# A compressed interaction network: two VectorE-split units per cross layer, deeper lookups, a second rot buffer

**Profile.** One profiled execution on the slowest core, in us unless ns is written; L12 is line 12 of the kernel. 1 busy time (PEld: TensorE's weight loads), 2 busy tenths in 40 slices (PEclk: granted clock), 3 DMA queues, 4 the chain that ended last, 5 costly groups with the idle time before them and its releaser, 6 DMA issues.

```text
span 521.7 us, 4539 instructions
## 1 busy us (share of the span) xinstructions
PE 487.6 (93%) x1476; PEld 278.4 (53%) x1476; DVE 407.0 (78%) x378; ACT 242.6 (46%) x304; POOL 387.2 (74%) x246
## 2 busy tenths in 40 slices
PE   0277899999999999999999999999999999999998
PEld 0034465555555565655555565656555555555452
DVE  1245899979897998989797989889897979796700
ACT  2233545545455456554454555465544545553402
POOL 6715888979788878889797888888897878555610
PEclk9989999999999999999999999999999999999799
DMA  7697979595969889695959698895959796991000
GB/s 220 168 230 187 225 199 270 157 263 148 245 148 243 194 219 227 188 230 162 222 135 258 158 248 183 209 225 163 235 139 237 181 255 149 238 220 56 1 0 0
DMA packets 28345, 96.96 MB, mean 186 GB/s; under 512 B 6433, under 2 KB 11777, under 8 KB 20130
## 3 DMA queue, kind: packets, MB, share of 16 engines
q1 hardware_dynamic: 24226, 95.63, 73.8%
q0 software_dynamic: 4096, 1.06, 1.8%
HBM read 95.09 MB, written 1.57 MB: 185 GB/s over the span
## 4 chain that ended last, share of the span: by engine, by line
PE 81%; DMA 6%; POOL 5%; DVE 3%; issue 3%; ACT 1%; SPq 0%; DVEq 0%
PE y L478 37%; PE y L468 11%; PE y L457 10%; PE y L455 10%; PE y L441 8%; POOL gathered L282 4%; DMA x_rows<-gathered 2%; DMA gathered<-table,idx 2%; DMA rot<-x_rows 2%; PE h L536 1%; PE z_psum L512 1%; DVE z_whole L347 1%; DVE z_plain L347 1%; PE z_psum L505 1%; PE z_psum L531 1%
## 5 line engine op out<-in xcount | busy, mean ns | idle before, releaser
L298 POOL TENSOR_TENSOR z_low<-z_whole,z_high 128x1024 fp32r<-128x1024 f32 x97 | 228.7, 2387 | 49.1 <-ACT z_high L551 48.9
L478 PE MATMUL y<-z_plain,w_plain 128*128 128x512 f32 x512 | 241.9, 595 | 2.8 <-DVE z_plain L347 2.8
L347 DVE TENSOR_TENSOR z_plain<-xrep,h 128x1024 f32<-128x1024 f32 x128 | 155.3, 1213 | 35.0 <-ACT h L548 32.7
L551 ACT ACTIVATE z_high<-z_whole 128x1024 fp32r<-128x1024 f32 x97 | 102.4, 1055 | 137.8 <-DVE z_whole L347 137.8
L282 POOL DMA_INDIRECT gathered<-table,idx x128 | 131.8, 1029 | 36.9 <-issue 36.6
L478 PEld LDWEIGHTS y<-z_plain,w_plain 128*128 128x128 f32 x512 | 96.8, 189 | 80.1 <-issue 69.9
L455 PE MATMUL y<-z_high,w_high 128*128 128x512 f32 x256 | 126.1, 493 | 1.7 <-ACT z_high L551 1.7
L347 DVE TENSOR_TENSOR z_whole<-xrep,h 128x1024 f32<-128x1024 f32 x97 | 117.5, 1213 | 0.0
L457 PE MATMUL y<-z_high,w_low 128*128 128x512 f32 x256 | 100.8, 394 | 0.0
L468 PE MATMUL y<-z_low,w_high 128*128 128x512 f32 x256 | 96.5, 478 | 0.2 <-POOL z_low L298 0.2
L441 PE MATMUL y<-z_plain,w_sb 128*128 128x512 f32 x128 | 61.8, 625 | 26.4 <-DVE z_plain L340 26.4
(11 more groups left out here) (30 smaller groups left out, 130.9 us busy)
## 6 DMA issues: line engine op xcount, KB each, us to landing
xrep<-x_rows SPq DMA_DIRECT2D x128, 512.0 KB, 14.3
rot<-x_rows SPq DMA_DIRECT2D x32, 512.0 KB, 5.8
rot<-x_rows SPq DMA_DIRECT2D x16, 256.0 KB, 3.1
gathered<-table,idx POOLq DMA_INDIRECT x128, 8.5
rest_rot<-x_rows SPq DMA_DIRECT2D x16, 128.0 KB, 2.2
z_whole<-w SPq DMA_DIRECT2D x2, 512.0 KB, 5.5
w_plain<-w SPq DMA_DIRECT2D x2, 512.0 KB, 6.4
x_rows<-gathered SPq DMA_DIRECT2D x16, 64.0 KB, 1.5
```

The source lines that it names most:

```text
L298: nc.gpsimd.tensor_tensor(out=z_low[:, no % SPLIT_RING, :, :], in0=z_whole[:, whole_no[layer, c, k] % WHOLE_RING, :, :], in1=z_high[:, no ...
L347: return nc.vector.tensor_tensor(out=to, in0=xrep[:, c % 2, UNIT * k:UNIT * (k + 1), :], in1=h[layer - 1][:].unsqueeze(1).to_broadcast([P, ...
L478: last = nc.tensor.matmul(y_of(layer, c)[:], w_plain[layer][:, j, t, :], z_plain[:, no % PLAIN_RING, t, :], start=k + t == 0, stop=False)
L551: return nc.scalar.activation(dst, src, ACT.Copy)
```

**Old kernel.**

| | before |
|---|---|
| median of 3 runs (lowest to highest) | 521.91 us (519.9 to 524.18) |
| profiled execution, own time | 524.66 us |
| its span | 521.7 us |
| PE busy | 487.6 us (93%) |
| DVE busy | 407.0 us (78%) |
| POOL busy | 387.2 us (74%) |
| ACT busy | 242.6 us (46%) |
| mean granted TensorE clock | 0.99 |

**Computes.**

```python
e = jnp.stack([tbl_0[ids[:, 0]], ..., tbl_31[ids[:, 31]]], axis=1)
for i in range(3):
    z = (x0[:, :, None, :] * h[:, None, :, :]).reshape(B, F * G, E)
    y = jax.nn.relu(jnp.einsum('oc,bce->boe', Ws[i], z) + bs[i][None, :, None])
    x_keep, h = (y[:, :half, :], y[:, half:, :])   # last layer: both are y
    xs.append(x_keep)
z = jnp.sum(jnp.concatenate(xs, axis=1), axis=2)
h = jnp.concatenate([z, dense_ctx], axis=1)
h = jnp.maximum(h @ W_top1 + b_top1, 0.0)
h = jnp.maximum(h @ W_top2 + b_top2, 0.0)
y = h @ W_top3
```

**Change tried.** Unit 4 of both cross layers is split by VectorE too. The lookups have three buffers and run three chunks ahead. The rotated rows have two buffers, and SyncE loads the next chunk's ahead of this chunk's repeated rows. ScalarE's evacuation of layer 0 is spread between the high parts of layer 2. Three small tensors move into a part of xrep that is free at the end.

```diff
-KINDS = "PSPSPSDP"
+KINDS = "PSPSDSDP"
...
+GATHER_RING = 3
+ROT_RING = 2
...
-            for c in range(chunks):
-                store_x0(c)
-                load_rot(c)
-                load_xrep(c)
+            store_x0(0)
+            load_rot(0)
+            load_xrep(0)
+            store_x0(1)
+            load_rot(1)
+            for c in range(1, chunks):
+                if c + 1 < chunks:
+                    store_x0(c + 1)
+                    load_rot(c + 1)
+                load_xrep(c)
...
-            for c in range(2):
+            for c in range(GATHER_RING - 1):
                 for q in range(LOOKUPS):
                     gather(c, q)
             make_rest_low(0)
+            for q in range(LOOKUPS):
+                gather(GATHER_RING - 1, q)
             for c in range(chunks):
                 make_lows(1, c)
                 if c + 1 < chunks:
                     make_rest_low(c + 1)
-                if c + 2 < chunks:
+                if c + GATHER_RING < chunks:
                     for q in range(LOOKUPS):
-                        gather(c + 2, q)
+                        gather(c + GATHER_RING, q)
                 make_lows(2, c)
...
                 for j, k in enumerate(SPLIT_UNITS):
                     make_high(2, c, k)
-                    if j == 1 and c + 1 < chunks:
-                        evacuate(0, c + 1)
+                    if c + 1 < chunks:
+                        if j == 1:
+                            evacuate_h(0, c + 1, 1)
+                        elif j == 2:
+                            evacuate_h(0, c + 1, 0)
+                        elif j == 3:
+                            evacuate_kept(0, c + 1)
```

More of the change, by code:

```diff
@@ L107, in cin_tower @@
         idx = sb("idx", [P, chunks, LOOKUPS], I32)
-        gathered = sb("gathered", [P, 2, LOOKUPS * EMB])
-        rot = sb("rot", [P, PAIR_TILES + 1, COLS])
-        rest_rot = sb("rest_rot", [FIELDS, 2, COLS])
+        gathered = sb("gathered", [P, GATHER_RING, LOOKUPS * EMB])
+        rot = sb("rot", [P, ROT_RING, PAIR_TILES + 1, COLS])
+        rest_rot = sb("rest_rot", [FIELDS, ROT_RING, 2, COLS])
         xrep = sb("xrep", [P, 2, CROSS_TILES, COLS])
@@ L134, in cin_tower @@
         top3_sb = sb("top3_sb", [P, tiles2])
-        out_sb = sb("out_sb", [1, batch])
-        dense_sb = sb("dense_sb", [EMB, batch])
-        top1d_sb = sb("top1d_sb", [EMB, hidden1])
         staging = z_whole[:].rearrange("p r u n -> p (r u n)")[:, 0:2 * SPLITS * UNIT * P]
@@ L147, in cin_tower @@
         top2_sb = spare[:, 2 * hidden1:2 * hidden1 + tiles1 * hidden2].rearrange("p (t n) -> p t n", t=tiles1)
+        of_top = 2 * hidden1 + tiles1 * hidden2
+        top1d_sb = spare[0:EMB, of_top:of_top + hidden1]
+        dense_sb = spare[0:EMB, of_top + hidden1:of_top + hidden1 + batch]
+        out_sb = spare[0:1, of_top + hidden1 + batch:of_top + hidden1 + 2 * batch]
         hid1 = z_plain[:].rearrange("p r u n -> p (r u) n")[:, 0:tiles1, 0:batch]
@@ L172, in cin_tower @@
         idx_ready = sem("idx_ready")
[L173 to L176, removed]
+        rows_gathered = [sem(f"rows_gathered_{u}") for u in "abc"]
+        x0_stored = [sem(f"x0_stored_{u}") for u in "abc"]
+        rest_loaded = [sem(f"rest_loaded_{u}") for u in "ab"]
+        rot_loaded = [[sem(f"rot_loaded_{u}{k}") for k in range(UNITS0)] for u in "ab"]
         xrep_loaded = [[sem(f"xrep_loaded_{'ab'[u]}{q}") for q in range(XREP_PARTS)] for u in range(2)]
@@ L216, in _ @@
                 sp.dma_start(w_plain[layer][:], w[:, 0:PLAINS]).then_inc(w_loaded[layer], 16)
-            sp.dma_start(dense_sb[:], dense).then_inc(dense_loaded, 16)
-            sp.dma_start(top1d_sb[:], top1[2 * P:2 * P + EMB, :]).then_inc(dense_loaded, 16)
             def store_x0(c):
-                u = c % 2
-                sp.wait_ge(rows_gathered[u], 16 * LOOKUPS * (c // 2 + 1))
+                u = c % GATHER_RING
+                sp.wait_ge(rows_gathered[u], 16 * LOOKUPS * (c // GATHER_RING + 1))
                 rows = x0_dram[c].rearrange("f (s n) -> (f s) n", s=QUARTER)
@@ L227, in load_rot @@
             def load_rot(c):
[L228 to L231, removed]
+                u = c % ROT_RING
+                sp.wait_ge(x0_stored[c % GATHER_RING], 32 * (c // GATHER_RING + 1))
+                if c >= ROT_RING:
+                    sp.wait_ge(rest_made, c - ROT_RING + 1)
+                    sp.wait_ge(plain_made, plain_no[0, c - ROT_RING, UNITS0 - 1] + 1)
                 at = x0_dram[c]
@@ L236, in window @@
                                    ap=[[COLS * step, count] for step, count in dims] + [[1, COLS]])
-                sp.dma_start(rest_rot[:], window(0, (1, FIELDS), (FIELDS // 2, 2))).then_inc(rest_loaded, 16)
-                sp.dma_start(rot[:, 0, :], window(0, (1, FIELDS), (0, QUARTER))).then_inc(rot_loaded[0], 16)
+                sp.dma_start(rest_rot[:, u, :, :], window(0, (1, FIELDS), (FIELDS // 2, 2))).then_inc(rest_loaded[u], 16)
+                sp.dma_start(rot[:, u, 0, :], window(0, (1, FIELDS), (0, QUARTER))).then_inc(rot_loaded[u][0], 16)
                 for k in range(UNITS0):
-                    sp.dma_start(rot[:, 1 + UNIT * k:1 + UNIT * (k + 1), :],
+                    sp.dma_start(rot[:, u, 1 + UNIT * k:1 + UNIT * (k + 1), :],
                                  window(UNIT * k, (1, FIELDS), (PAIR_TILES, QUARTER), (1, UNIT))
-                                 ).then_inc(rot_loaded[k], 16)
+                                 ).then_inc(rot_loaded[u][k], 16)
             def load_xrep(c):
@@ L269, in _ @@
             sp.wait_ge(split_made, splits_to[2, chunks - 2])
+            sp.dma_start(dense_sb, dense).then_inc(dense_loaded, 16)
+            sp.dma_start(top1d_sb, top1[2 * P:2 * P + EMB, :]).then_inc(dense_loaded, 16)
             sp.dma_start(top1_sb, top1[0:2 * P, :].rearrange("(t p) n -> p t n", t=2)).then_inc(top_loaded, 16)
@@ L272, in _ @@
             sp.wait_ge(score_ready, 1)
-            sp.dma_start(out, out_sb[:]).then_inc(out_stored, 16)
+            sp.dma_start(out, out_sb).then_inc(out_stored, 16)
             sp.wait_ge(out_stored, 16)
@@ L278, in gather @@
             def gather(c, q):
-                u = c % 2
-                if q == 0 and c >= 2:
-                    pool.wait_ge(x0_stored[u], 32 * (c // 2))
+                u = c % GATHER_RING
+                if q == 0 and c >= GATHER_RING:
+                    pool.wait_ge(x0_stored[u], 32 * (c // GATHER_RING))
                 nc.gpsimd.indirect_dma_start(
@@ L326, in make_rest @@
             def make_rest(c):
-                dve.wait_ge(rest_loaded, 16 * (c + 1))
+                u = c % ROT_RING
+                dve.wait_ge(rest_loaded[u], 16 * (c // ROT_RING + 1))
                 if c:
@@ L330, in make_rest @@
                     dve.wait_ge(rest_high, 3 * c)
-                nc.vector.tensor_tensor(out=rest_whole[:], in0=rest_rot[:, 1, :],
-                                        in1=rest_rot[:, 0, :], op=ALU.mult).then_inc(rest_made, 1)
+                nc.vector.tensor_tensor(out=rest_whole[:], in0=rest_rot[:, u, 1, :],
+                                        in1=rest_rot[:, u, 0, :], op=ALU.mult).then_inc(rest_made, 1)
             def make_layer0(c):
+                u = c % ROT_RING
                 for k in range(UNITS0):
                     no = plain_no[0, c, k]
-                    dve.wait_ge(rot_loaded[k], (32 if k == 0 else 16) * (c + 1))
+                    dve.wait_ge(rot_loaded[u][k], (32 if k == 0 else 16) * (c // ROT_RING + 1))
                     if no >= PLAIN_RING:
@@ L341, in make_layer0 @@
                         out=z_plain[:, no % PLAIN_RING, :, :],
-                        in0=rot[:, 1 + UNIT * k:1 + UNIT * (k + 1), :],
-                        in1=rot[:, 0:1, :].to_broadcast([P, UNIT, COLS]),
+                        in0=rot[:, u, 1 + UNIT * k:1 + UNIT * (k + 1), :],
+                        in1=rot[:, u, 0:1, :].to_broadcast([P, UNIT, COLS]),
                         op=ALU.mult).then_inc(plain_made, 1)
@@ L428, in _ @@
             dve.wait_ge(score_acc, 1)
-            nc.vector.tensor_copy(out_sb[:], y[0][0:1, 0:batch]).then_inc(score_ready, 1)
+            nc.vector.tensor_copy(out_sb, y[0][0:1, 0:batch]).then_inc(score_ready, 1)
         @block.tensor
@@ L504, in top_dense @@
                 for t in range(tiles1):
-                    nc.tensor.matmul(mlp[t][:, 0:batch], top1d_sb[:, P * t:P * (t + 1)], dense_sb[:],
+                    nc.tensor.matmul(mlp[t][:, 0:batch], top1d_sb[:, P * t:P * (t + 1)], dense_sb,
                                      start=True, stop=False)
@@ L571, in make_rest_high, with evacuate_h @@
                                rest_whole[:]).then_inc(rest_high, 1)
-            def evacuate(layer, c):
+            def evacuate_h(layer, c, side):
                 acc = y_of(layer, c)
@@ L578, in evacuate, with evacuate_kept @@
                     act.wait_ge(split_used, splits_to[1, c])
[L579 to L582, removed]
```

(16 more changed lines are left out.)

**Estimate beforehand.** The prediction took TensorE to bound the kernel's middle before, and GpSimd's late low part to set rounds afterwards. Twelve rounds with lookups at +2.5 us gave +30 us, the rest gave back about 1: 551 us, range 536 to 560.

**Effect.** New time over old: 1.0492, so slower.

The changed kernel took 549.07 us (median of 4 runs), the kernel before 523.04 us beside it: 1.0492 times as long, 95% interval 1.0445 to 1.0539.

What follows compares the result with a forecast made beforehand.

Steps and rivals of the forecast that it cites:

- the chain that delays the low part: GpSimd, layer 2: the rest product gates its rounding, eight lookups and the first low part; slack before TensorE wants it 0.2 us.
- TensorE bounds the middle of the kernel before: Middle of the kernel: one chunk runs from layer 0 to layer 0 in 28.50 us, with no gap in TensorE's chain.
- the split takes 0.66 us a round off its work: TensorE, cross layers: a split unit costs 1.39 us, a plain one 1.72; 0.33 saved twice a chunk, about 10.5 over 16.
- two more subtractions push the rest product back: VectorE: about 1.2 us a chunk ahead of the rest product, moving its start from 22.44 to about 24.7 us after layer 0.
- the round becomes 41.2 - 9.9 = 31.3 us: Rounds with lookups: low part done at 41.2, wanted 9.9 into the next round; 31.0 with a quicker rest part, +2.5 each.
- the split evacuation can be left out: ScalarE's split layer-0 evacuation, like the rot buffers, touches no wait of the chain through the lookups; no time was given it.
- the sum: Whole kernel: 12 rounds with lookups at +2.5 us, so +30 us; the rest give back about 1; 551 us predicted.
- the deeper lookups and the rot buffers stretch a steady round: Steady rounds: deeper lookups leave GpSimd's order within a round alone; the rot buffers touch no wait of this chain.
- The rival: GpSimd gets through earlier, TensorE stays the bound, 10.5 us come through, for 511 us; faster by over 1% had chance 0.20.

**Why the prediction came out near the time, and where its steps failed.**

The kernel was forecast at 551 us and took 549. The direction was right, and so was the chain that delays the low part, but three steps were wrong, and the closeness of the number is luck: the errors offset each other.

**Main cause.** A round is the time from one layer 0 on TensorE to the next. The second VectorE-split unit makes TensorE wait in two places of layer 2, and each of them alone uses up more than the 0.7 us a round that the split saves it. One is GpSimd's first low part, behind eight lookups that start only after VectorE's rest product (the one for the rest of layer 0). The other is ScalarE's high parts, behind pieces of the layer-0 evacuation. The split loses even alone: on the kernel before, with nothing else changed, it took 1.0318 (1.0254 to 1.0383) of the time. In the changed kernel with SyncE's old order, both in place gave rounds of 30.29 us, the lookups cut in two (four of the eight behind the lows of layer 2) 29.07, the evacuation moved behind the high parts 29.33, and both 27.88; the last kernel took 0.9753 (0.9681 to 0.9825) of the time before. The other loss is one at the start, where SyncE asks for repeated rows 7.8 us later than before: with SyncE's order alone put back the changed kernel took 540.0 us, not 549.1.

**That TensorE bounds the middle of the kernel before, and that the split takes 0.66 us a round off its work: right.** It was 28.61 us a round before and 27.88 us where both waits were taken away. In the changed kernel none of it is seen.

**That two more subtractions push the rest product back, and through it the lookups and the first low part: right.** The product was forecast at 24.7 us after TensorE's layer 0 and the low part at 41.2; the trace after has 24.87 and 41.25. With unit 4 of both layers not split and all other parts of the change kept, rounds went back to 28.69.

**That the round becomes 41.2 - 9.9 = 31.3 us: wrong, and the step that failed worst.** The forecast took the 41.2 us from a layer 0 to the low part, less the 9.9 us after which the next round wants it, as the length of every round with lookups. But the low part that comes late belongs to the next round, so the chain spans two: 41.3 us to the low product, then 18.0 to the end of that round, hence 59.3 us for two, 29.6 for one. A round of 31.3 us would be the long one of a pair whose other round has no wait at all and takes 27.9. The trace after shows this as rounds in pairs, a short one and a long one: 120.27 to 179.61 is 59.34. The pair from 240.49 to 301.37 has 60.88, because TensorE's clock fell in it. The windows of that short round, that long one, and a long one without the fall (columns: stretch, length, busy time of PE, PEld, DVE, ACT and POOL, granted clock, DMA share, GB/s):

```profile
240.49:269.55 29.06, 28.56 (x95) 17.29 (x94) 26.85 (x25) 16.47 (x20) 22.55 (x13) 1.00 0.81 194
269.55:301.37 31.82, 29.84 (x95) 18.51 (x94) 26.95 (x25) 16.57 (x20) 26.37 (x18) 0.95 0.80 194
149.33:179.61 30.28, 28.31 (x95) 17.29 (x94) 26.85 (x25) 16.46 (x20) 25.36 (x16) 1.00 0.80 201
```

So the steady rounds grew by 1.4 us each, not 2.5, about 16 us in place of 30. Three of the eleven rounds had such a fall of the clock (granted 0.95), about 4.5 of the 16 us; the chain by itself gave 1.0 us a round.

**That the split evacuation can be left out, because it touches no wait of this chain: wrong.** Of the chain through the lookups it was nearly true; but between five high parts it makes a wait of its own. In the changed kernel a round without a wait for the low part still took 29.06, 1.2 over its matmuls, and with the order of loads put back and the lookups cut in two every round was 29.07. Moving the evacuation behind the high parts there took 20 us off, 529.0 to 509.1. The trace of before hid this. With four high parts a layer ScalarE was early enough: TensorE's high products waited for it 1.7 us in all and their weight loads 8.0, where after they waited 6.3 and 27.8. With the evacuation spread but unit 4 not split, rounds were 28.69, so it takes the fifth high part as well.

TensorE keeps its order, so a late high part also holds what is ready behind it: the last plain unit's product was made at 252.33 and multiplied at 254.41. The Trainium skill says of matmuls, in "TensorE: Matmul & The Clock Gate", section "The mechanism", that they are "strict FIFO, no reordering"; the trace agrees.

**That the sum has no term for the order of loads: an omission of about 9 us.** The prediction weighed only whether the deeper lookups and the rot buffers stretch a steady round. SyncE now asks for chunk 1's repeated rows behind the store and the rot load of chunk 2, at 54.66 us and not 46.87. VectorE waited four times for them, 6.2 us in all, its rest product came late, TensorE stood 3.67 us for the low part in the round after, and the two rounds from the layer 0 of chunk 1 on took 68.0 us, 9.1 longer than before. With only SyncE's old order put back they took 60.6. With the new order kept and half of the lookups moved behind the lows of layer 2 they took 62.9, so over half of this loss goes through the lookups too.

These misses offset each other: 14 us too much in the rounds, though the clock, which the sum had no term for, added 4.5 to what was measured, and 9 us too little at the start. The rival, that GpSimd gets through in time and 511 us come out, did not happen. What the split saves TensorE came through only where both waits were taken away (509.09 us).

**What to carry to other kernels.**

When a producer moves back, follow its chain to the consumer and count how many rounds the chain spans before you turn its length into a period: a late part for the next round costs half of what one for the same round would. When taking a wait away gives less than it seemed to hold, look for a second one at the same height, and remove each with and without the other: here each alone left the round above 29 us, and only both together gave 27.88. Short work that others need at once, such as the high parts here, goes ahead of evacuations that have time, and a prefetch put ahead of a load in one queue delays that load in the first rounds.

**What the runs showed of the hardware.**

In the changed kernel TensorE's clock fell after some waits of 2 us and not after others. Behind a wait of 1.98 us (ending at 281.78) matmuls went from 0.40 to 0.63 us each for about 3 us and their starts from 0.23 to 0.43 us apart, which is the lower of the clock's two levels, 1.2 in place of 2.4 GHz. The granted clock of that round was 0.95, and the round was 1.5 us longer than one with a wait of 1.97 us (ending at 161.55) and a granted clock of 1.00. The length of the wait did not decide it: a wait of 1.94 us (ending at 220.90) was followed by a fall too. What did was not found.

GpSimd's rest part, the same 32x512 subtraction, took 1.27 to 2.69 us. It took 2.68 where VectorE's two layer-0 products ran back to back (266.77 us, after). It took 1.55 where VectorE stood 0.16 us between them for a load (220.56, before), and there the second product took 2.08 us, not 1.21. The low parts of the cross layers, which overlap with VectorE's cross products, stayed at 2.39 us on average in both kernels. The layer-0 products read both inputs from SBUF, the cross products one from SBUF and h from PSUM. The Trainium skill states, in "SBUF — State Buffer", section "Who interferes with whom", that a VectorE instruction with two SBUF inputs contends with a GpSimd instruction that reads SBUF, and one with at most one SBUF input, outside VectorE's two-port modes, does not. The traces agree with both halves, though no run here took this contention away by itself.
